# Group sums moved into the last attention chunks, and the top-32 search reads its logits from PSUM

## The edit

Group sums: the transposes, sums and evacuations of chunks 0 to 4 are put into the last two chunks of the second attention (sums of chunk 4 right after it), those of 5 to 7 follow. TensorE transposes `normed` itself, without the copy by VectorE. Each half of the features gives 64 of the 128 group rows by one matmul (the group order in the weights changes with it). The transposed rows of all chunks are kept in places where weights had been, so the tile pipeline has no copy, transpose and evacuation of rows (`prepare_rows`, `evac_hs`), and the matmul reads the activations in place (`prepare_acts` goes). Logits: `save_logits` goes; VectorE's first round of `max` and `match_replace` reads the PSUM bank, and `match_replace` writes the SBUF tile. The reciprocal of the sums goes from VectorE to GpSimd, as a power of -1. The first gelu covers one tile only. The last tile's products are made on VectorE, and the output is stored in six pieces, the last of two tiles. The bias additions of the last rows on GpSimd move behind the scale and shift.

```diff
@@ tiles @@
-        groups = big[:, :]
+        group_at = lambda c: slice((c + 4) % 8 * CHUNK, (c + 4) % 8 * CHUNK + CHUNK)
+        groups = [big[:, group_at(c)] for c in range(CHUNKS)]
...
-        rows2 = [at(first, 1024, "p (t d) -> p t d", t=CHUNK_TILES) for first in (H, PROBS)]
-        rowsT2 = [at(first, 1024, "p (m n) -> p m n", m=KH) for first in (HT, DEN)]
-
-        hs = [at(i * 256, 256) for i in range(2)]
-        hsT = [at(512 + i * 256, 256, "p (k n) -> p k n", k=KH) for i in range(2)]
-        acts = [at(1024 + i * 128, 128) for i in range(2)]
+        homes = [w[:, i:i + CHUNK] for w in (kvqo[0], heavy_w, kvqo[1]) for i in range(0, w.shape[1], CHUNK)]
+        rowsT = [[homes[KH * c + k] for k in range(KH)] for c in range(CHUNKS)]
...
-        rowsT_banks = [front, score]
+        rowsT_banks = [front] * 5 + [score, front, score]
+        sums_banks = [F0] * 4 + [M0, M1, M0, M1]
...
@@ SyncE @@
-            for b in range(BATCH):
-                sp.wait_ge(G["x_new"], 8 * (b + 1))
-                sp.dma_start(out_dram[:, 8 * b:8 * b + 8, :], x[:, 8 * b:8 * b + 8, :]).then_inc(out_done, 16)
-            sp.wait_ge(out_done, 16 * BATCH)
+            ends = [8, 16, 24, 28, 30, TILES]
+            for t0, t1 in zip([0] + ends, ends):
+                sp.wait_ge(G["x_new"], t1)
+                sp.dma_start(out_dram[:, t0:t1, :], x[:, t0:t1, :]).then_inc(out_done, 16)
+            sp.wait_ge(out_done, 16 * len(ends))
...
@@ GpSimd @@
+            def inverse_sums(t, e):
+
+                pool.wait_ge(G["exp_ready"], t * 2 + 2)
+                if not isinstance(t, int) or t >= 2:
+                    pool.wait_ge(G["in_scaled"], t - 1 + FIRST)
+                pool.tensor_tensor(inv_sum[e][:, :], exp_sum[e][:, :], minus_one[:, :], ALU.pow).then_inc(G["inv_ready"], 1)
+
             def gate_tile(t, e):
 
 
+                inverse_sums(t, e)
...
@@ ScalarE @@
+            def evac_rowsT(c, halves=range(KH)):
+                act.wait_ge(G["hT_ps"], c + 1)
+                for k in halves:
+                    act.activation(rowsT[c][k], rowsT_banks[c][k][:, :], ACT.Copy).then_inc(G["hT_sb"], 1)
+
+            def save_sums(c):
+                act.wait_ge(G["sums_ps"], c + 1)
+                act.activation(groups[c], sums_banks[c][:, :], ACT.Identity, bias=bn_cols[:, 0:1]).then_inc(G["sums_sb"], 1)
...
+                if rows:
+                    evac_rowsT(2 * (c - CHUNKS + 2))
+                if rows and not nxt:
+                    for p in range(4, PAIRS):
+                        exp(s, c, p)
                 inverse(s, step, c, 0)
...
+                if rows:
+                    save_sums(2 * (c - CHUNKS + 2))
...
+                if rows:
+                    evac_rowsT(2 * (c - CHUNKS + 2) + 1)
                 inverse(s, step, c, 1)
+                if rows:
+                    save_sums(2 * (c - CHUNKS + 2) + 1)
...
-            def prepare_rows(t, e):
-
-                act.wait_ge(G["hsT_ps"], t)
-                act.activation(hs[e], normed[:, ds(t, 1), 0:DIM].rearrange("p a d -> p (a d)"), ACT.Copy).then_inc(G["hs_ready"], 1)
-
-            def prepare_acts(t, e):
-
-                act.wait_ge(G["logit_ps"], t)
-                act.activation(acts[e], groups[:, ds(t * P, P)], ACT.Copy).then_inc(G["acts_ready"], 1)
-
-            def evac_hs(t, e):
-                act.wait_ge(G["hsT_ps"], t + 1)
-                act.wait_ge(G["full_ps"], t)
-                act.activation(hsT[e], F0[:, 0:2 * P].rearrange("p (k n) -> p k n", k=KH), ACT.Copy).then_inc(G["hsT_sb"], 1)
-
-            def save_logits(t, e):
-                act.wait_ge(G["logit_ps"], t + 1)
-                if not (isinstance(t, int) and t == 0):
-                    act.wait_ge(G["taken_ready"], t - 1)
-                act.activation(work[e], mid[e][:, :], ACT.Copy).then_inc(G["work_ready"], 1)
+            def activate(c, first=0, last=CHUNK):
+                cols = groups[c][:, first:last]
+                act.activation(cols, cols, ACT.Gelu, bias=bn_tmp[:, 4:5], scale=bn_tmp[:, 2:3]).then_inc(G["acts_ready"], 1)
...
-                if ahead:
-                    prepare_rows(t + 1, 1 - e)
-                    prepare_acts(t + 1, 1 - e)
-                    evac_hs(t + 1, 1 - e)
...
-                if ahead:
-                    save_logits(t + 1, 1 - e)
...
+            activate(0, 0, P)
+            activate(0, P, CHUNK)
+            for c in range(1, CHUNKS):
+                activate(c)
             act.preload_act_table_set("natural_log_exp_and_others")
...
@@ VectorE: gate_tile, last_tile @@
-                dve.wait_ge(G["work_ready"], t + 1)
+                dve.wait_ge(G["logit_ps"], t + 1)
+                if t >= 2:
+                    dve.wait_ge(G["taken_ready"], t - 1)
                 if t:
                     dve.wait_ge(G["minus_ready"], t)
                 for r in range(4):
                     for br in range(2):
-                        cols = work[e][:, br * DIM:(br + 1) * DIM]
+                        cols = slice(br * DIM, (br + 1) * DIM)
+                        source = work[e][:, cols] if r else mid[e][:, cols]
                         if r:
                             dve.wait_ge(top_step, t * 16 + (4 * r + br - 1))
-                        dve.max(top8[:, r, br, :], cols).then_inc(top_step, 1)
+                        dve.max(top8[:, r, br, :], source).then_inc(top_step, 1)
                     for br in range(2):
-                        cols = work[e][:, br * DIM:(br + 1) * DIM]
+                        cols = slice(br * DIM, (br + 1) * DIM)
+                        source = work[e][:, cols] if r else mid[e][:, cols]
                         dve.wait_ge(top_step, t * 16 + (4 * r + br + 1))
-                        dve.match_replace(cols, top8[:, r, br, :], cols, FOUND).then_inc(top_step, 1)
-                dve.wait_ge(G["exp_ready"], t * 2 + 2)
-                if t >= 2:
-                    dve.wait_ge(G["in_scaled"], t - 1 + FIRST)
-                step.did(dve.reciprocal(inv_sum[e][:, :], exp_sum[:, :]))
-                dve.wait_ge(top_step, t * 16 + 16)
-                step.settle()
-                dve.sem_inc(G["top_ready"], 1)
+                        dve.match_replace(work[e][:, cols], top8[:, r, br, :], source, FOUND).then_inc(top_step, 1)
+
+            def last_tile(t, e):
+
+                rows = x[:, t, :]
+                for br, first in ((1, 1), (0, 2)):
+                    half = taken[:, br * DIM:(br + 1) * DIM]
+                    dve.wait_ge(G["part_ready"], t * 3 + first)
+                    step.did(dve.tensor_tensor(half, expw[e][:, br * DIM:(br + 1) * DIM], half, ALU.subtract))
+                    step.settle()
+                    if br:
+                        dve.wait_ge(G["sparseT_ps"], t)
+                        dve.tensor_tensor(sparse, half, normed[:, t, 0:DIM], ALU.mult).then_inc(G["sparse_ready"], 1)
+                dve.wait_ge(G["part_ready"], t * 3 + 3)
+                step.did(dve.tensor_tensor(out_part, out_part, taken[:, 0:DIM], ALU.mult))
+                step.settle()
+                dve.wait_ge(G["bias_added"], CHUNKS)
+                step.did(dve.tensor_tensor(rows, rows, out_part, ALU.add))
+                step.settle()
+                dve.wait_ge(G["in_ps"], t + 1)
+                dve.wait_ge(G["inv_ready"], t + 1)
+                dve.wait_ge(G["x_new"], t)
+                dve.scalar_tensor_tensor(out=rows, in0=out_banks[e][:, 0:DIM], scalar=inv_sum[e][:, 1:2], in1=rows,
+                                         op0=ALU.mult, op1=ALU.add).then_inc(G["x_new"], 1)
...
+                group_stats(4)
+                gate_rows_of(CHUNKS - 1)
+                group_stats(5)
+                dve.wait_ge(G["hT_ps"], CHUNKS)
+                dve.wait_ge(G["hT_sb"], 2 * CHUNKS - 2)
+                dve.tensor_copy(rowsT[CHUNKS - 1][1], rowsT_banks[CHUNKS - 1][1][:, :]).then_inc(G["hT_sb"], 1)
+                group_stats(6)
+                group_stats(7)
...
@@ TensorE @@
+            def transpose_rows(c):
+                pe.wait_ge(G["h_ready"], c + 1)
+                if c == 0:
+                    for ready in ("q_sb", "q_low"):
+                        pe.wait_ge(S[1][ready], 2 * CHUNKS)
+                elif c <= 4:
+                    pe.wait_ge(G["sums_sb"], c + FIRST)
+                else:
+                    pe.wait_ge(G["hT_sb"], 2 * (c - 1))
+                for k in range(KH):
+                    for t in range(CHUNK_TILES):
+                        mm = pe.transpose(rowsT_banks[c][k][:, t * P:(t + 1) * P], normed[:, c * 4 + t, k * P:(k + 1) * P], ident[:, :])
+                mm.then_inc(G["hT_ps"], 1)
...
+                for k in range(KH):
+                    mm = pe.matmul(sums_banks[c][64 * k:64 * k + 64, :], conv_bd[:, k, :], rowsT[c][k], start=True, stop=True)
+                mm.then_inc(G["sums_ps"], 1)
...
+                scores(s, l, c, e, b, 0, False)
+                project_out(s, l, c - 1, 0)
```

(191 more changed lines are left out.)

66 lines of the change are left out of this document (19 added, 47 removed).

## The program it belongs to

```python
def _gated_bottleneck(x2d, conv_w, conv_b, gamma, beta, lin_w, lin_b):
    xc = jnp.einsum('ngf,gf->ng', x2d.reshape(n, g, 4), conv_w) + conv_b   # sums over groups of 4 features
    mean = jnp.mean(xc, axis=0)                                           # over all 4096 rows
    var = jnp.mean((xc - mean) ** 2, axis=0)
    xn = (xc - mean) * jax.lax.rsqrt(var + BN_EPS) * gamma + beta
    return jax.nn.gelu(xn, approximate=False) @ lin_w.T + lin_b
...
score_out = softmax(_gated_bottleneck(x2d, so_...))        # 256 logits a row
s_v_out, s_i_out = jax.lax.top_k(score_out, 32)
full = jnp.einsum('blc,co->blo', x, weight)
out_branch = full, kept only at the 32 places of s_i_out, times s_v_out
score_in = softmax(_gated_bottleneck(x2d, si_...))         # 256 more
s_v_in, s_i_in = jax.lax.top_k(score_in, 32)
x_sparse = x, kept only at the 32 places of s_i_in, times s_v_in
in_branch = x_sparse @ weight
return out_branch + in_branch + bias
```

## Where the time went without the edit

| what | value |
|---|---|
| time, median of 3 | 775.71 us (774.83 to 775.89) |
| the profiled execution's own time, and its span | 773.64 us, 771.8 us |
| TensorE, VectorE, ScalarE, GpSimd busy | 77%, 68%, 54%, 57% |
| 480 to 520 us (end of attention): TensorE, VectorE, ScalarE, GpSimd busy of 40 us | 32.57, 19.55, 20.80, 20.46 |
| 650 to 700 us (tile pipeline): TensorE, VectorE, ScalarE, GpSimd busy of 50 us | 35.36, 48.29, 36.66, 33.07 |
| group sums on the chain of waits, of one chunk: transposes (L1689), sums (L1697) | 0.87 to 1.08 us, 1.72 us |
| one round (2 max, 2 replace) of VectorE in the tile pipeline, start to start (643.39 to 644.83) | 1.44 us |
| first tile: scale and shift done (L510), last gelu issued (L780, three together), table load (L876) | 555.20, 559.26, 562.11 us |

### Profiler output for the unedited kernel

The page is one execution under the profiler, slowest core; times in us unless marked ns, Lnnn a source line. Parts: engine busy times, 40 slices in busy tenths (PEclk is TensorE's granted clock), DMA queues, the critical chain, the costliest instruction groups (busy, mean ns, idle before and its releaser), DMA issues.

```text
span 771.8 us, 12107 instructions
## 1 busy us (share of the span) xinstructions
PE 590.8 (77%) x3215; PEld 341.4 (44%) x3215; DVE 525.5 (68%) x1775; ACT 418.7 (54%) x940; POOL 436.5 (57%) x512
## 2 busy tenths in 40 slices
PE   4689999977676389978679999866767776666762
PEld 3235444436543268855244454344334433333431
DVE  2758888746788761324527777534389999999993
ACT  2556766551534102323367677533777777777762
POOL 2715655445966777684826555551036666766664
PEclk9979999989978699989879999997989999999995
DMA  8700000000000011210000000000000010010101
GB/s 285 293 2 1 1 1 2 7 1 1 1 1 1 0 41 54 59 31 26 13 1 1 1 1 1 1 1 0 0 0 0 0 56 0 0 55 0 55 0 55
DMA packets 15792, 20.31 MB, mean 26 GB/s; under 512 B 2264, under 2 KB 14076, under 8 KB 15488
## 3 DMA queue, kind: packets, MB, share of 16 engines
q1 hardware_dynamic: 11656, 16.26, 6.2%
q0 software_dynamic: 3072, 2.13, 1.0%
q10 hardware_dynamic: 1016, 1.33, 0.5%
HBM read 16.54 MB, written 9.45 MB: 34 GB/s over the span
## 4 chain that ended last, share of the span: by engine, by line
PE 39%; issue 20%; POOL 17%; DVE 14%; ACT 6%; DMA 1%; POOLq 1%; DVEq 0%; ACTq 0%; SPq 0%
PE bank L1407 6%; POOL arena L524 5%; PE bank L1484 5%; PE bank L1468 4%; PE bank L1473 3%; POOL x L517 3%; POOL arena L531 3%; PE bank L1450 3%; DVE max L927 2%; POOL big L479 2%; PE bank L1401 2%; PE bank L1634 2%; PE bank L1697 2%; PE bank L1645 2%; PE bank L1555 2%
## 5 line engine op out<-in xcount | busy, mean ns | idle before, releaser
L1247 DVE MAX8 arena<-arena 128x8 f32<-128x256 f32 x256 | 95.5, 415 | 15.2 <-ACT arena L802 8.6
L1251 DVE MATCH_REPLACE8 arena<-arena 128x256 f32<-128x256 f32 x256 | 102.7, 409 | 0.0
L524 POOL TENSOR_TENSOR arena<-arena 128x512 f32<-128x512 f32 x32 | 40.7, 1273 | 68.8 <-ACT arena L822 68.8
L927 DVE TENSOR_REDUCE max<-bank 128x8 bf16<-128x512 f32 x128 | 79.1, 681 | 0.8 <-PE bank L1420 0.8
L1407 PE MATMUL bank<-arena,kvqo 128*128 128x512 f32 x128 | 63.3, 620 | 2.9 <-ACT arena L629 1.9
L1484 PE MATMUL bank<-kvqo,arena 128*128 128x256 f32 x256 | 61.3, 385 | 2.5 <-DVE arena L938 2.5
L620 ACT ACTIVATE arena<-x,shift,rstd 128x256 f32 (+1 forms) x64 | 33.2, 589 | 51.8 <-POOL shift L394 51.7
L1739 PE MATMUL bank<-gate_all,arena 128*128 128x256 f32 x128 | 44.2, 476 | 15.1 <-ACT arena L815 15.1
L458 POOL TENSOR_SCALAR arena<-big,logit 128x1024 bf16<-128x1024 f32 x16 | 45.4, 2849 | 15.2 <-PE bank L1565 12.4
L1484 PEld LDWEIGHTS bank<-kvqo,arena 128*128 128x128 f32 x256 | 47.3, 190 | 13.8 <-issue 7.6
L1726 PE MATMUL bank<-gate_all,arena 128*128 128x256 f32 x128 | 37.0, 413 | 16.6 <-ACT arena L828 16.5
(11 more groups left out here) (243 smaller groups left out, 1528.5 us busy)
## 6 DMA issues: line engine op xcount, KB each, us to landing
out<-x SPq DMA_DIRECT2D x4, 1024.0 KB, 4.4
x<-in_x SPq DMA_DIRECT2D x1, 3072.0 KB, 23.0
heavy_w<-in_heavy_w SPq DMA_DIRECT2D x1, 2048.0 KB, 11.4
arena<-rows_in SPq DMA_DIRECT2D x4, 257.0 KB, 2.8
x<-in_x SPq DMA_DIRECT2D x2, 512.0 KB, 9.5
kvqo<-in_kvqo SPq DMA_DIRECT2D x2, 512.0 KB, 9.1
kvqo<-in_kvqo SPq DMA_DIRECT2D x1, 1024.0 KB, 13.3
rows_out<-arena SPq DMA_DIRECT2D x4, 256.0 KB, 2.1
```

The costliest lines, as they stand in the source:

```text
L524: pool.tensor_tensor(taken, expw[e], taken, ALU.subtract).then_inc(G["taken_ready"], 1)
L927: dve.tensor_reduce(max16[:, t, :, 2 * m:2 * m + 2], quad[j % 4][:, :].rearrange("p (i r k) -> p i r k", i=4, r=2), AX_X, ALU.max).then_in ...
L1247: dve.max(top8[:, r, br, :], cols).then_inc(top_step, 1)
L1251: dve.match_replace(cols, top8[:, r, br, :], cols, FOUND).then_inc(top_step, 1)
```

## A guess before measuring

The prediction took a barrier (statistics over all rows before the first gelu), then VectorE in the tile pipeline, to bound the kernel. Savings of 16 + 4 + 10 + 4 = 34 us gave 741.5 us, between 732 and 752.

## On the chip

The edit saved 5.0% of the run time.

The changed kernel takes 736.24 us (median of 4 runs, 734.8 to 736.66) against 775.27 us (773.01 to 775.89): ratio 0.9498, 95% interval 0.9475 to 0.9522. The profiled execution took 736.02 us with a span of 734.2 us; that of before, 773.64 and 771.8 us.

| stretch | before | after | saved |
|---|---|---|---|
| start to the projection of the last chunk's queries (L1407, now L1417) | 481.10 | 482.65 | -1.55 |
| from there to the end of attention's last output product | 38.5 | 43.6 | -5.1 |
| from there to the end of the statistics | 33.9 | 10.9 | 23.0 |
| to VectorE's first max | 8.6 | 4.1 | 4.5 |
| first max to the last replacement | 196.3 | 185.0 | 11.2 |

The account below looks back on a forecast made before the run.

Parts of the forecast that it names:

- The barrier: Statistics over all rows before the first gelu: 28.6 us become about 6, attention grows 5 to 8, 16 us saved.
- The first tile: VectorE's 8.6 us wait for the copied logits: one tile's gelu and no copy save some 4 us.
- The pipeline: VectorE's 0.37 us between tiles, 11.8 us over 32, goes; 2 us given back for reading PSUM, 10 us saved.
- The rival: Tile pipeline: GpSimd with the power sets the pace, costing 37 us instead of saving 10; chance of slower 0.03.
- The end: After the last reciprocal: VectorE's own last tile and a store of two tiles save 4 us.

## Afterwards

### Why the prediction was right, and where its terms were off

The forecast was 741.5 us, 732 to 752, faster; measured were 736.24. **Two causes carry it.** VectorE paces the last stage, busy 50.00 of 50 us after the change, and the change takes 0.35 us a tile off it (6.13 to 5.78): with the reciprocal alone put back on VectorE the kernel took 749.25 us. And the group sums, a barrier bound by TensorE behind a pause of 8.4 us, start without that pause, run at half width, and stand in part inside attention; with its cost to attention the barrier became 17.9 us shorter. Two smaller ones are the first tile (4.5 us) and the end (5.5 us).

- **The barrier, forecast 16 us, measured 17.9.** The forecast cut the 28.6 us from VectorE's first copy to the end of the statistics to about 6, filled the wait for the last rows with other chunks' sums, and let attention grow by 5 to 8. All three came so: 5.8 us pass from the last chunk's rows to the end of the statistics (531.40 to 537.20), the 5.1 us before these rows are filled, and attention grew by 5.1 us. But part of this was luck, for the price under it did not hold. The forecast took 2.7 us of TensorE a chunk, as before; sums of half the width took 1.01 to 1.03 us in most chunks instead of 1.72, which it did not price. With full width put back the kernel took 742.91 us: attention was 8.7 us longer than before, 8.1 us stood behind the last rows, and the barrier was only 11.6 us shorter than before (60.8 against 72.4). The Trainium skill, "TensorEngine Tiling (Array Packing)", section Key Properties, says that different tiles of the array can run weight loads and matmuls in parallel, and its table of theoretical speedups gives up to 2 times for a dimension of at most 64; the runs give 1.70 behind attention (1.72 over 1.01) and 1.89 inside it (1.91 over 1.01).
- **Where the work stands.** The forecast put the gain down to moving it into attention's idle time. With all eight chunks' sums put behind attention, the barrier was only 4.9 us longer (742.89 us). Not waiting for the last chunk's rows was worth more: with that wait added too, 6.6 us (748.70 us). The remaining 6.4 us of the 17.9 are what is between that last run and the kernel before: the 2.9 us copy by VectorE and the 0.7 us less for each chunk's sums (5.5 us), less about 1.3 us for the table load, which the kernel before had behind its last save, and 0.5 us of attention; this sum is worked out, not run.
- **The first tile, forecast 4 us, measured 4.5.** The size was right, the account was not. The forecast read the 8.6 us that VectorE waited as mostly scale and shift, one chunk's gelu, the first logits and their copy. But in ScalarE's order the copy stood behind the gelus of all eight chunks, from 555.38 to 561.5 us, of which the first chunk's took 0.82. What the change took off is the wait behind the other seven: with the copy put back behind the gelus, and the first gelu still of one tile, VectorE started 4.3 us later and the kernel took 741.07 us. That the size fitted is luck.
- **The pipeline, forecast 10 us, measured 11.2.** Mechanism right; the 2 us given back for reading PSUM were too much. With the copy back, a tile took 5.76 us, against 5.78 with PSUM read: 0.6 us over 32 tiles. The Trainium skill, "VectorE: DVE Perf Modes", in its section on the TRN2 errata, gives VectorE 120 fixed cycles from PSUM and 58 from SBUF at 0.96 GHz. From that comes an estimate of 65 ns more per instruction and 8 us for the 128 of them. Measured are 5 ns (409 against 404 for max, 405 against 400 for replacement); the measurement decides.
- **The rival, GpSimd at 7.3 us a tile and 789 us.** It did not happen: the power took 0.71 us, outside VectorE's path, and GpSimd was busy 41.0 of 50 us, 4.7 us of 5.78 a tile, where the forecast had 5.3.
- **The end, forecast 4 us, measured 5.5.** With four stores put back the kernel took 738.77 us, so 2.5 us are the small last store. The term was short because the last tile's products on VectorE saved about 3 us besides; that share is by difference and was not tested.
- **A difference outside the change, 1.55 us.** In the profile after, the last chunk's query projection starts later, and the stages of the first feed-forward part from 190 to 240 us, which the change does not touch, ran at a granted clock of 0.82 and 0.77, where it had been 0.93 and 0.84. This compares one profiled execution of each: the one before was 1.6 us faster than its kernel's median (773.64 against 775.27), and other executions of the kernel before spread over 770.63 to 777.34 us. In the seven profiles that hold the change the projection starts at 482.65 to 484.96 us. Whether the change has a part in it, and why the clock came out lower, stays open.

The terms forecast as 34 us came to 39.1 (17.9, 4.5, 11.2, 5.5), less the 1.55 us: 37.6 us between the two profiled executions, 39.0 between the medians.

### What to carry to other kernels

On an engine that is busy all the time, price the gap that an operation makes, not the operation: 0.15 us of reciprocal stood for 0.38 us a tile and some 12 us in all, while four copies a tile on an engine with slack were worth nothing. Before moving a barrier's work elsewhere, look whether it can simply start earlier and run narrower: not waiting for the last rows gave 6.6 us here and half width about as much, the new place 4.9. And a copy that is cheap in the steady state may stand in a long queue once, at the start of a pipeline, where the wait behind that queue counts in full: here 4.3 us.

### What the runs showed of the hardware

- A pause of TensorE was paid twice. After 5.3 us of waiting, 16 transposes took 3.48 us at a granted clock of 0.57, near the lower of its two levels (1.2 GHz); without the wait they took 1.91 us at 1.00 (2.4 GHz). The kernel before had the same at its barrier, after 8.4 us of waiting: 3.65 us for its first 16 transposes, at 0.50.
- Four passes of group sums over 512 columns took 1.72 us at 128 columns of weights (1.91 to 1.93 inside attention) and 1.01 to 1.10 us as two pairs of 64 columns that write different halves of the partitions, though each single record still shows 0.59 to 0.64 us: the records overlap more.
- VectorE's max and replacement, same lines and data, have shorter records in the changed kernel: 404 and 400 ns from SBUF, against 415 and 409 ns before and 414 and 410 ns with the reciprocal alone put back. A round stayed at 1.44 us from start to start, so that this did not reach the time; the cause is not known.
